# A bias operand of 128 rows instead of six in the expert products of a routed MoE kernel

**Trace summary.** One profiled execution on the slowest core, in us unless ns is written; L12 is line 12 of the kernel. 1 busy time (PEld: TensorE's weight loads), 2 busy tenths in 40 slices (PEclk: granted clock), 3 DMA queues, 4 the chain that ended last, 5 costly groups with the idle time before them and its releaser, 6 DMA issues.

```text
span 323.3 us, 4810 instructions
## 1 busy us (share of the span) xinstructions
PE 242.5 (75%) x1118; PEld 156.3 (48%) x1119; DVE 189.9 (59%) x379; ACT 121.0 (37%) x252; POOL 163.6 (51%) x231
## 2 busy tenths in 40 slices
PE   5695489113743047999999999999999999999500
PEld 2341144012543032666766667666676666766400
DVE  4569999999995991344444444434444344443335
ACT  4476736436634220333333333332323333333024
POOL 5186556656668335244554545545455454542400
PEclk9978969755555559999999999999999999999755
DMA  6540000033563000001001010010100101110066
GB/s 178 184 111 0 0 1 3 0 97 95 162 170 105 0 2 24 24 18 32 26 28 31 24 32 22 29 30 24 32 28 26 32 24 30 27 30 2 2 198 193
DMA packets 18950, 16.82 MB, mean 52 GB/s; under 512 B 3950, under 2 KB 14706, under 8 KB 18934
## 3 DMA queue, kind: packets, MB, share of 16 engines
q1 hardware_dynamic: 14332, 10.99, 11.9%
q0 software_dynamic: 2496, 4.66, 5.5%
q10 hardware_dynamic: 2112, 1.05, 1.1%
HBM read 12.40 MB, written 4.75 MB: 53 GB/s over the span
## 4 chain that ended last, share of the span: by engine, by line
PE 56%; DVE 23%; issue 6%; DMA 5%; SPq 4%; ACT 4%; POOL 2%; POOLq 0%; ACTq 0%; DVEq 0%
PE bank L1224 10%; PE bank L1223 10%; PE bank L1245 8%; PE bank L1222 6%; PE bank L1225 6%; PE bank L1233 5%; PE bank L1247 3%; PE bank L1213 3%; PE bank L1246 3%; DVE den L811 2%; DVE num L816 2%; DVE lo_oh L1013 2%; DMA zrow<-expert_rows 2%; DVE rstd L755 1%; DVE qq L827 1%
## 5 line engine op out<-in xcount | busy, mean ns | idle before, releaser
L1043 DVE TENSOR_TENSOR hid<-silu,bank 128x512 f32<-128x512 f32 x39 | 26.8, 688 | 82.5 <-PE bank L1225 78.9
L462 POOL DMA_INDIRECT expert_rows<-yrow,sca_now x39 | 39.5, 1012 | 34.4 <-POOL sca_now L459 34.4
L451 POOL DMA_INDIRECT rows<-xn_rows,gat_now x39 | 38.8, 995 | 30.7 <-POOL gat_now L448 28.4
L1245 PE MATMUL bank<-w_two,hh 128*128 x156 | 42.0, 346 | 1.0 <-DVE yrow L1053 1.0
L701 ACT ACTIVATE hh<-bank 128x512 fp32r<-128x512 f32 x39 | 23.3, 598 | 45.6 <-PE bank L1233 45.6
L695 ACT ACTIVATE silu<-bank 128x512 f32<-128x512 f32 x39 | 23.3, 597 | 42.1 <-PE bank L1225 42.1
L1224 PE MATMUL bank<-w_two,xh 128*128 x78 | 39.0, 500 | 0.0
L1223 PE MATMUL bank<-bias,sel 6*128 x78 | 38.9, 499 | 0.0
L364 POOL TENSOR_TENSOR w_two<-w_raw,w_two 128x512 fp32r<-128x512 f32 x24 | 31.7, 1345 | 14.1 <-ACT w_two L538 14.1
L1246 PE MATMUL bank<-w_two,hl 128*128 x156 | 34.9, 224 | 0.0
L1047 DVE TENSOR_TENSOR hl<-bank,hh 128x512 fp32r<-128x512 f32 x39 | 27.0, 692 | 12.6 <-issue 6.4
(11 more groups left out here) (151 smaller groups left out, 439.0 us busy)
## 6 DMA issues: line engine op xcount, KB each, us to landing
w_raw<-in_wexp SPq DMA_DIRECT2D x24, 256.0 KB, 3.0
zrow<-expert_rows SPq DMA_DIRECT2D x8, 256.0 KB, 5.1
xs<-in_x SPq DMA_DIRECT2D x4, 256.0 KB, 3.3
xn_rows<-xn ACTq DMA_DIRECT2D x4, 256.0 KB, 2.3
out<-xs SPq DMA_DIRECT2D x4, 256.0 KB, 2.7
rows<-xn_rows,gat_now POOLq DMA_INDIRECT x39, 2.6
expert_rows<-yrow,sca_now POOLq DMA_INDIRECT x39
bias<-bias_rows SPq DMA_DIRECT2D x1, 96.0 KB
```

What stands on the lines that cost most here:

```text
L451: g.indirect_dma_start(out=rows[:, p], out_offset=None, in_=xn2_d, in_offset=bass.IndirectOffsetOnAxis(ap=gat_now[:, p:p + 1], axis=0))\
L462: g.indirect_dma_start(out=z_d, out_offset=bass.IndirectOffsetOnAxis(ap=sca_now[:, p:p + 1], axis=0), in_=yrow[:, p], in_offset=None, boun ...
L1043: v.tensor_tensor(hid[:, p], silu[:, p], pe_h2[p][:], ALU.mult).then_inc(hid_ready, 1)
L1245: m.matmul(pe_y[:, 0:2 * C], hh[:, p, part], w_two[:, bass.ds(at, 2 * C)], start=f == 0, stop=False)
```

**Timings so far.**

| what | value |
|---|---|
| time, median of 3 (lowest to highest) | 323.79 us (323.4 to 324.95) |
| the profiled execution's own time | 325.02 us |
| its span | 323.3 us |
| PE busy | 242.5 us (75%) |
| DVE busy | 189.9 us (59%) |
| POOL busy | 163.6 us (51%) |
| ACT busy | 121.0 us (37%) |
| PE busy within 135 to 260 us, granted clock | 125.0 of 125 us, 1.00 (2.4 GHz) |

**Reference program.**

```python
x = x + _L0_attn_ref(_layernorm(x), Wk, Wv, Wr, Wo, time_decay, time_first, mix_k, mix_v, mix_r)
x = x + _L0_ffn_ref(_layernorm(x), router_w, w1, b1, w2, b2, w3, b3)
# _L0_ffn_ref, 2048 tokens, H = 128, F = 512, E = 8 experts, the best K = 2 of each token:
    probs = jax.nn.softmax(xf @ router_w, axis=-1)
    top_p, top_i = jax.lax.top_k(probs, K)
    combine = jnp.sum(jax.nn.one_hot(top_i, E) * top_p[..., None], axis=1)
    for e in range(E):
        h = jax.nn.silu(xf @ w1[e] + b1[e]) * (xf @ w2[e] + b2[e])
        y = h @ w3[e] + b3[e]
        out = out + combine[:, e, None] * y
```

**Patch.**

`bias` and the three `sel` get 128 partitions. GpSimd clears `bias` after its last weight split, and the DMA that brings the six rows back waits for that. `sel` is made as before, by selections over the partition number, so that rows from six on are zero. `xn` and `xnT` move to the end of their group of buffers, and with that the place that `bias` takes over from an earlier phase is another.

```diff
-        sel_tmp = sb("sel_tmp", [6, P])
-        sel = [sb(f"sel{i}", [6, P], f32r) for i in range(3)]
+        sel_tmp = sb("sel_tmp", [P, P])
+        sel = [sb(f"sel{i}", [P, P], f32r) for i in range(3)]
...
+        bias_clear = sem("bias_clear")
...
-            xn = sp("xn", [P, NC, CT, C])
-            xnT = sp("xnT", [C, 1 + T])
...
             xn2T = sp("xn2T", [C, 2, CW])
+            xnT = sp("xnT", [C, 1 + T])
+            xn = sp("xn", [P, NC, CT, C])
...
-        bias = sp("bias", [6, E * F], f32r)
+        bias = sp("bias", [P, E * F], f32r)
...
-            sp.dma_start(bias[:].bitcast(f32), bias_d.rearrange("b h f -> (b h) f")).then_inc(bias_back, 16)
+            sp.wait_ge(bias_clear, 1)
+            sp.dma_start(bias[0:6].bitcast(f32), bias_d.rearrange("b h f -> (b h) f")).then_inc(bias_back, 16)
...
             for k in range(6, PIECES):
                 weights_lo(k)
+            pool.wait_ge(rwkv_ready, NC)
+            g.memset(bias[:].bitcast(f32), 0.0).then_inc(bias_clear, 1)
```

**After the run.** New time over old: 0.950, so faster.

The changed kernel takes 307.67 us (median of 10 runs, 306.83 to 308.83), the kernel before 324.02 us in the runs beside it (median of 10). The ratio is 0.950, 95% interval 0.947 to 0.952: 16.35 us, or 5%, faster. One run of the kernel before took 340.12 us in a disturbed state of the chip; the ratio leaves it out, and without it the median of the kernel before is 323.79 us.

A forecast was written before the change was run, and what follows sets the result against it. TensorE paces the expert stage until GpSimd's 4.06 us round becomes the limit. Gains of 12.6, 2.4 and about 3 us sum to 18, less a possible 0.6 for clearing: 306.5 us, between 301 and 314.

The forecast's parts named there:

- The break: Expert stage, TensorE's up products: each change between 6-row and 128-row operands breaks the stream, 0.40 us per half tile.
- The size of TensorE's gain: Expert stage: 0.80 us less per tile, a little more from the down bias; round from about 4.48 to 3.6 or 3.7.
- GpSimd takes over: Expert rounds: GpSimd's scatter and gather need 4.06 us without waiting and become the limit; 0.37 us times 34 is 12.6.
- the first tiles: First three expert tiles, ahead of the first scatter, run at TensorE's pace: 2.4 us gained.
- the last five: Last five expert tiles, which have no gather: about 3 us gained.
- The clearing: GpSimd memset of 4096 columns after the last weight split: some 3.5 us in a 2.8 us gap, routing 0.6 later.
- competition with VectorE: Part of the slower case only: the clearing competes with VectorE while delaying the routing; no separate size given.
- The sum: Whole kernel: 18 us gained from rounds, first three and last five tiles, against 0.6 us possible routing delay; 306.5 us predicted.
- The way to the other side: TensorE's excess belongs to the product's place, not its rows; nothing gained, clearing delays routing: 326 us; chance of slower 0.03.

**Why the prediction was right, and which term missed.**

The main cause of the 5%: the six-row products broke TensorE's stream of 128-row products, with starts 0.33, 0.43 and 0.33 us apart around each, and with 128 rows there is no break (0.23 to 0.24 us). GpSimd's round of 4.08 us then stopped the gain at less than half of what TensorE's saving is worth without that limit (16.35 of 36 us). With everything else of the change kept and only six rows read in the products, the kernel took 325.47 us; with 128 rows it took 307.67 us.

- **The break is one of row count.** The prediction read it from the starts around the bias product, against 0.23 us between 128-row products of equal columns. That it lies in the change of rows and not in the product, the kernel with six rows and the two bias products of a tile's up products side by side shows: one break less in a tile, and 308.61 us without any clearing. The prediction also held that an operand's weights aren't in place when its turn comes. The traces fit that: the load of a six-row operand among 128-row ones, and the load after it, start with their own products, while 128-row loads among their like start one product earlier. The Trainium skill, "TensorEngine Tiling (Array Packing)", Key Properties, says "Mode switching requires drain", and lists under Available Configurations arrays of 128, 64 or 32 rows. The runs agree with that: 6 and 64 rows cost alike (325.47 and 325.28 us), and 96 rows, more than the smaller configurations have, cost nothing (308.25 us). That a product of 64 rows or fewer is such a switch, and that the waiting is a drain, is a reading; the traces show only that the starts and the loads are late.
- **The size of TensorE's gain.** Forecast were 0.80 us in the up products and "a little more" in the down product, a round of 3.6 to 3.7 us. With GpSimd's index copies and its loop taken out of the changed kernel the round is 3.44 us instead of 4.49: the up products went from 2.74 to 1.97 us (0.77), and the down products with the next rows' transpose from 1.39 to 1.12 us (0.27). The down product's bias was under-sized, which mattered little for the time, since GpSimd set most of the rounds.
- **GpSimd takes over.** This was the step that gave the size. From a round of 4.41 us with 0.35 us of waiting the prediction took 4.06 us as GpSimd's floor; after the change its rounds are 4.08 us with no wait for yrow. Forecast were 12.6 us from the rounds, measured 13.5 over 33 rounds: the forecast took 0.37 us of a possible 0.42 for a round without a reason, and 0.41 were measured (4.49 to 4.08); forecast 2.4 us for the first tiles, measured 2.3; forecast about 3 for the last five, measured 2.9. With the index copies of GpSimd removed as well and its loop written out, the changed kernel took 285.04 us, and the kernel before with the same edit 321.46 us: TensorE's saving is worth 36 us when GpSimd doesn't hold the rounds, and GpSimd kept 20 of them.
- **The clearing.** Here a term missed. The memset took 3.51 us, and 3.5 were forecast. The forecast named only a memset of 512 columns at 0.52 us, which times eight is 4.2 us; with the 0.10 us of the same trace's one-column memsets as a fixed part it comes to 3.5 us, but that step wasn't stated. The cost was forecast as a delay of 0.6 us (3.5 less a gap of 2.8 is 0.7), from GpSimd starting its own routing work later. Measured were 1.6 us until the index tile in the traces, and 1.75 us in the time of the kernel that keeps all of the change but reads six rows. The delay came through VectorE: one instruction over 32 columns took 2.01 instead of 0.18 us and ended with the memset, while a two-input and a reducing instruction before it kept their 0.59 and 0.42 us beside the same memset. The Trainium skill, "SBUF — State Buffer", Who interferes with whom, describes this: GpSimd and VectorE share a pair of ports that one of them holds for a whole instruction, a tensor_scalar can run in a mode that needs the pair when its operands allow it, while a tensor_reduce doesn't contend, nor a two-input one against an instruction that only writes. The three durations agree. That it is the ports, and not something else that the memset holds, was not tested apart. The forecast's phrase on competition with VectorE stood only in its way to a slower kernel.
- **The sum.** 18 us less 0.6 us is 17.4 us, which from 323.79 us gave about 306.5 us; 307.67 us were measured. Part of this closeness is luck: the rounds gave 0.9 us more than forecast (13.5 for 12.6), the clearing took 1.0 us more (1.6 for 0.6), and the two cancel. The two profiled executions even differ by just the 17.4 us that were forecast, but that of the kernel before took 325.02 us, 1 us above its median; in which stretch it lost this isn't known. So the 1.2 us between forecast and time are no measure of the clearing.
- **The way to the other side** held that the excess belongs to the product's place, so that nothing is gained. The products kept their places, and the excess went (starts 0.23 to 0.24 us apart).

**What to carry to other kernels.**

In a stream of matmuls that use the whole array, look at the distance from start to start, not at durations: a product of few rows can cost more than its columns, and half of the price falls on the distances before and after it (of 0.40 us, 0.10 before, 0.20 in its own, 0.10 after). Give it more rows, with zeros (here 96 did as well as 128, and 64 did nothing), or put the few-row ones side by side, which here gave nearly the same with no clearing at all (308.61 and 307.67 us). Before counting the whole saving, subtract the waits from the next engine's round: here that floor, 4.06 us, set the gain better than TensorE's own saving did.

**What the runs showed of the hardware.**

- 64 rows interrupt a stream of 128-row fp32r products as 6 do (0.33, 0.43 and 0.34 us from start to start), and 96 rows don't (0.23 to 0.24 us). The weight load takes 0.18 to 0.19 us with any of them.
- One change to few rows and back among products of 512 columns costs 0.40 us at full clock (granted clock 1.00, that is 2.4 GHz), also with two few-row products between. Around the down product's bias of 128 columns it cost 0.27 us.
- A GpSimd memset of 4096 fp32 columns over 128 partitions took 3.51 us. A VectorE tensor_scalar of 32 columns beside it lasted until its end (2.01 or 2.02 us in five kernels, 0.18 us in the three without the memset), while a tensor_tensor and a tensor_reduce kept their 0.59 and 0.42 us.
- On GpSimd a copy of one index column costs 0.2 us of work and 0.8 to 0.9 us more until the indirect DMA that needs it is issued. Without the copies GpSimd issued gather after scatter with 0.30 us between them, but the scatter still started 0.89 us after the end of VectorE's yrow for which it had waited (198.22 to 199.11 us). So the 0.89 us isn't the copy's own: it stands between whatever the scatter waited for and its start.
